# Regrouping the rounds of routed experts: (0,1), (2,3), (4,5), (6), (7) in place of (0), (1,2), (3,4), (5,6), (7)

**Profiler page.** How to read it: one execution, slowest core, us unless ns; L and a number is a source line. 1 busy time by engine, 2 the same in 40 slices (tenths; PEclk the granted TensorE clock), 3 DMA queues, 4 the chain that set the end, 5 groups by cost and what they waited for, 6 DMA issues and landing times.

```text
span 1140.8 us, 18431 instructions
## 1 busy us (share of the span) xinstructions
PE 933.5 (82%) x6018; PEld 584.7 (51%) x6018; DVE 820.2 (72%) x2014; ACT 713.2 (63%) x1209; POOL 455.2 (40%) x420
## 2 busy tenths in 40 slices
PE   4196898988996799998999999999787968885660
PEld 2053454545553456655556666665565635662440
DVE  3756275779778888786897899889787668762442
ACT  5668374795886776677878675696745376441220
POOL 1324233254235653374334633551531384333323
PEclk9598898989997999999999999999999989997885
DMA  5476401010011202323451345555367855877763
GB/s 204 150 212 210 153 20 56 19 57 1 2 56 61 93 20 72 104 86 90 124 151 36 104 125 161 154 183 156 104 194 213 265 182 176 241 247 234 242 208 103
DMA packets 103001, 150.25 MB, mean 132 GB/s; under 512 B 8435, under 2 KB 75507, under 8 KB 102907
## 3 DMA queue, kind: packets, MB, share of 16 engines
q1 hardware_dynamic: 96763, 132.29, 37.9%
q0 software_dynamic: 6144, 16.79, 4.7%
HBM read 104.48 MB, written 44.56 MB: 131 GB/s over the span
## 4 chain that ended last, share of the span: by engine, by line
PE 49%; DVE 14%; DMA 13%; ACT 10%; issue 6%; POOL 5%; SPq 2%; POOLq 0%; DVEq 0%; ACTq 0%
PE bank L757 15%; PE bank L758 14%; PE bank L759 14%; DMA xs<-sorted_x 4%; DMA yg<-sorted_y,row 3%; DMA downw<-down_dram 2%; DVE X L1739 2%; DMA gu_dram<-dt 2%; PE bank L775 2%; PE bank L1024 1%; PE bank L897 1%; POOL sorted_x L1896 1%; POOL hTl L1847 1%; POOL dt L1878 1%; SPq L642 1%
## 5 line engine op out<-in xcount | busy, mean ns | idle before, releaser
L1847 POOL TENSOR_TENSOR hTl<-sg,hTh 128x512 f16<-128x512 f32 (+1 forms) x88 | 110.0, 1251 | 268.5 <-ACT hTh L1167 268.3
L757 PE MATMUL bank<-yTh,Wh 128*128 128x512 f16 x256 | 101.8, 398 | 28.0 <-POOL yTl L1839 24.7
L757 PE MATMUL bank<-Wh,hTh 128*128 128x256 f16 (+1 forms) x352 | 98.2, 279 | 11.2 <-POOL hTl L1847 11.0
L1912 POOL DMA_INDIRECT yg<-sorted_y,row x64 | 68.1, 1064 | 96.6 <-DVE fin L1545 53.6
L758 PE MATMUL bank<-yTl,Wh 128*128 128x512 f16 x256 | 101.3, 396 | 0.0
L759 PE MATMUL bank<-yTh,Wl 128*128 128x512 f16 x256 | 101.1, 395 | 0.0
L758 PE MATMUL bank<-Wl,hTh 128*128 128x256 f16 (+1 forms) x352 | 98.0, 278 | 0.0
L759 PE MATMUL bank<-Wh,hTl 128*128 128x256 f16 (+1 forms) x352 | 97.8, 278 | 0.0
L757 PE MATMUL bank<-xTh,Wh 128*128 128x512 f16 (+1 forms) x224 | 86.0, 384 | 10.2 <-ACT sg L1160 5.5
L1160 ACT ACTIVATE sg<-bank 128x512 f32<-128x512 f32 (+1 forms) x88 | 52.4, 597 | 66.3 <-PE bank L759 57.0
L758 PE MATMUL bank<-xTl,Wh 128*128 128x512 f16 (+1 forms) x224 | 85.5, 382 | 0.0
(11 more groups left out here) (255 smaller groups left out, 2827.4 us busy)
## 6 DMA issues: line engine op xcount, KB each, us to landing
guw<-gu_dram SPq DMA_DIRECT2D x99, 352.0 KB, 3.7
downw<-down_dram SPq DMA_DIRECT2D x99, 176.0 KB
xs<-sorted_x SPq DMA_DIRECT2D x52, 256.0 KB
sorted_y<-ys SPq DMA_DIRECT2D x47, 256.0 KB, 3.5
sorted_x<-ys SPq DMA_DIRECT2D x2, 3072.0 KB, 15.7
pj<-in_wpack_dram SPq DMA_DIRECT2D x5, 996.5 KB, 4.8
xa<-in_x_dram SPq DMA_DIRECT2D x8, 512.0 KB, 4.0
mix<-in_x_dram SPq DMA_DIRECT2D x16, 256.0 KB, 3.4
```

What stands on the lines that cost most here:

```text
L757: pe.matmul(dst, lhs[0], rhs[0], start=first, stop=False, skip_group_check=True)
L1847: pool.tensor_tensor(hTl[0:m, n % HR, :], sg[0:m, n % SR, :], hTh[0:m, n % HR, :], ALU.subtract).then_inc(h_lo, 1)
L1912: pool.indirect_dma_start(out=yg[g % NG][:], out_offset=None, in_=sorted_y[r % 2][0:tiles_in(r) * P, :], in_offset=at, bounds_check=tiles_ ...
```

**Timings so far.**

| what | before |
|---|---|
| time, median of 3 runs | 1136.4 us |
| span of the profiled execution | 1140.8 us |
| TensorE (PE) busy | 933.5 us, 82% |
| VectorE (DVE) busy | 820.2 us, 72% |
| ScalarE (ACT) busy | 713.2 us, 63% |
| GpSimd (POOL) busy | 455.2 us, 40% |
| mean granted TensorE clock | 0.927 of full |
| DMA queue of the hardware ring | 132.29 MB, 37.9% of 16 engines |

**Task.**

```python
x = L0_attn_x                                                        # (2, 2048, 256)
x = _layernorm(x + _L0_attn_ref(x, w_qkv, w_swiglu, w_out))          # cumulative exp(k) mean, SwiGLU of width 1024
x = _layernorm(x + _L0_ffn_ref(x, ...))                              # base + shared + 6 routed low-rank experts, top 2
x = _layernorm(x + _L1_attn_ref(x, in_proj, gate_proj, out_proj, conv, dt, A, B, C, D))
                                                                     # causal conv of 4, state scan s = d*s + b, gate
x = _layernorm(x + _L1_ffn_ref(x, gate_weight, w_gate, w_up, w_down, sw_gate, sw_up, sw_down))

def _L1_ffn_ref(...):            # 8 experts of width 176, top 2, and a shared one of width 352
    scores = softmax(x @ gate_weight.T)
    topk_w, topk_idx = top_k(scores, 2);  topk_w = topk_w / sum(topk_w)
    g = silu(einsum('th,efh->tef', x, w_gate)) * einsum('th,efh->tef', x, w_up)
    expert_out = einsum('tef,ehf->teh', g, w_down)
    return einsum('te,teh->th', cw, expert_out) + swiglu_mlp(x, sw_gate, sw_up, sw_down)
```

**Change tried.** The entries of `ROUNDS` are changed: three rounds of two units come first and two rounds of one unit last. The number of tiles is 99 in both (15 for a round of one unit, 23 for a round of two), in 52 pairs. Which of the two sorted sets a unit uses, and which scatter the load of a unit's tokens into a reused buffer waits for, follow from `ROUNDS`. The order of all engines' steps and the banks are given anew. No step's own work is changed. The order of PE is shown whole; those of the other engines and the banks are left out.

```diff
--- before.py
+++ after.py
@@ -45,7 +45,7 @@
 NG = 3
 NX = 1
 NT = 4
-ROUNDS = [(0,), (1, 2), (3, 4), (5, 6), (7,)]
+ROUNDS = [(0, 1), (2, 3), (4, 5), (6,), (7,)]
 MAXT = 24
 FH = F1 // 2
 
@@ -135,55 +135,55 @@
 
 
 ORDER = {
-    "PE": ("AAAAAAAAAAAAAHHHAAHHHAAAAAAAHHAHHHHHAHAAHHHHHHHHHHHHHAAHHAAAAAAAHHAHHHAHAHAHHHHHHHKHKHHKKHHKKHHHAAKA"
-            "AKAAHAHAHAHHLAHLHHLAHALHAHLHHLHKKHHLHLHLHKKLHHKHKHHHKLKHHLHHHLHHALHRHRAHLAKKAHRRRRKARLHARLHRARLHKHAK"
-            "AHKHHALRKRLKHHAHARHAHHLRHQHHLLHLLLHLHHHHHLLRHHLLAHRRRAHHHHAAALAHAHARRHLARHHHLAHHLHHALAAHKKMHLHLHLHHH"
-            "HMMKHKMHMMHMMLLMHHKHKLHHHKQKHHHHHAHAHHHAAARRHAMRRRRKKHMAKRRHMKHRAMKRAMHKAHHMMKHMKRRHAMHMARHAHMHRMHMH"
-            "MHLHMLMMLHLMLMLHMMHMHMHLMMRHLHHLLAHRRRAMHMAHAHMAHLAHRRAHMARHLMAMHHHMLAHMHMLHAHAMMAMHLHMLMHLHLKKHMHMM"
-            "HKMHMHKHMLLHMMKMKMLHHKQHKHHMHMMHMHMHHHRRMMHMHMHKMRRKHRKHMHRMHMKHMKMHKRHRHMKRMHRMKHMHMHHMHMHMRHMHLMLR"
-            "MMLRLMLMRMLMMMMHRLMLLMLMMRRRMKKHLLMMLLMMMRRMMMRMLMMMMHMHMLLLMMMMKMMKMMMLLMMLMMMHHMQMMMMHMMHMHMMMKMMK"
-            "MHMHKMKMMMMHHMMMMMHHHMRRMMHRRRRMMRRMRRMHMMRRRMHRMMMHMMMMMMMRMMMMMMRRRMMMMMMMMRRMMRMMMHHMQMMMMHHMMHMM"
-            "MHMMHMMMHHMMMMMMMMMMMMMMMMMMMMMMMMMMMMMMMMMMMMMMMMMMMMMMMMMM"),
...
+    "PE": ("AAAAAAAAAAAAAHHHAAHHAAAAAAAHHAHHHHHAHHAAHHHHHHHHHHHHHAAHHAAAAAAAHHAKKHHAKAAKHHHHHHHHKHHKHHHHKKHHHHAA"
+            "HHHHAAAAAAAKKHHAKKLHALHAAKHKHLLHKKHLHHLHHHHRRLRRRLHRLHHHLHAARHAAAAAAHALHARRRHLHAHHAALHHRHLRHHHLRHLHL"
+            "HLRHHHRHHRRLLRHHHHHLKKHRKKRHHRHKKHHQHHHHKKHAAHHHAAAAAAHHHHHKKHHKAKHHHAKHKHHAHMAAKKMHHHMLMHLHHMLMHMLM"
+            "MLRRLMHMRMRLMMRLLRLAAHMHMHAAAAAAAMHRMHMARHLRAHRAAMHMLHMHMHLKMHKHMHLHRMMRHMMHLRHLHLMHLRMHMHMMHRHRRMHR"
+            "LLMHMHHMHKKMHLHRMRHKHMKMRMHMHKKQHHMMHMHMHMHHHMMHMHMHMHHHMHMAKKHHKKMHHHKHKMHALLMMHKKMHHHMMHHHMAMHMAMA"
+            "MLARRALARMAMLMRLMAMRRMLMLMLRMMHLRAHRMAAMHRMMKKLLMMMRRMLMMRLMRMMMLMMMMRMMMLLLMMMRRRMMMMMLLMLRRMMMRMMM"
+            "MQKKHHHHHHMKMKMKKHHHHHHHHHHMHHMMHHMHHMMMHMMHHHHMMHMHMHMLLMMMLLMLMLMMMHLKMMKMLMMHLHMLMKMKMMMHLLKMLKML"
+            "MMMHMMHKKLMMMHHLLLMMMMMHRRLLMLMMMMRRQMMMRRHHMMHHHRHMRHHHRHRMMMHHMMRMMMRRRMMMMMMMMMMRMMMMMMRRRMMMMMMR"
+            "RMMMRMMMHQHHMMHHHMMHMMHHMMMMMMMMMMMMMMMMMMMMMMMMMMMMMMMMMMMM"),
...
 }
-BANKS = ("2345672345672345672345672345672354673254673254673254673254637254637254637245672346572346572364573264"
...
+BANKS = ("2345672345672345675624376254376524736524736254736254736254763254763257632576325476325347625347623476"
...
```

More of the change, by code:

```diff
@@ L147 @@
[L147 to L156, removed]
-            "MMMMMMMMMMMMMMMMMMMMMMMMMMMMMMMMMM"),
@@ L158 @@
[L158 to L177, removed]
-}
@@ new lines @@
+    "ACT": ("AAAWWWWWWWWAAAAAWAAAAAWWWWWWWWAAAAAAWWWWAAAAAAWWWWWWWWAAHHHAAAHHAAAWAAAAWHHHWHAHHAWAAAHHWHAHHAAAWAAA"
+            "HHHAAHHAAAAAAAAAAKKHHAKAAAAHHHHHHKAKHHKHAAAAAAHHHAAHHAAAAAAAAAAKKHHKLALHKHAKAAKLALLLHHALLAAALLHLARRH"
+            "AALHRHRRRRLRHRRLLRHLLALLALLLLLLLLAALAALAALAAAARRRHRHLRRRRRRLRLAHHRRRRRHHLLRRRRAAHLLRRHLAHARHRHRRAHHR"
+            "HAAAHALLAAHHKKRHLRKHHHKKRKHHHAHAHAAHHAAAAHHKKHHAAAAKHHKHHKHKAMAAAAMHMLMALHMLLMAMLALMAMHALRLRLALARRML"
+            "MMLLHHLLMMHRRRRRRRAARMLLLLLLALAAAAAALLLLLAAALMMHRMRRHHMLLRRLRRARHMRHRALLAAAMMMHHLLKMRRRRKRHMHLLRRRMM"
+            "RHMLMRRHHRRMAHMRMRHMRMHAAAHMLLAMAAMHMHHMKLRHHMRKHMKMKMRMHMMHMHMHMHMMHHMMMHHMMAKKHHHHKMKHHMKHLKMMLAMH"
+            "MMHHMAHMHAMAMAAMLLARRALLAARRMAMLMLRRLMLLLMLRRRLMRLMRRMRMLLMLLHLLALRRMMLRLRLRLRLRRLMRLRLRMRRMRRKRKARA"
+            "AALRMMMMLLMRRMMLLMMMRRLLMMMMLMMRRRMMMAMMMMMLLMRRMLMMMAAARMAMMAHKHHMMKKKHHMHHHHHHMHHMMHMHHMMMMMHHHMMM"
+            "HMHMLLMMMLLLMLLLMLLLMMMHKMLMKMMLMLLMLLMLLLLKLLLLLLLMMMMHLLLKMKLLMKMMMMLLMHLLMMMLMMMMMRRLLHMHHMMMMLRR"
+            "RRMMMRRRRHMMRHRHHMRHHRRHRRMRRRRRMMRMRRRRMRRRMMMRMMRMMRMMRMRMMMMRRMMMMRMMMMMMMRRMMMMMMRHHMMMHHMHHMMMM"
+            "MMMMMMMMMMMMMMMMMMMMMMMMMMMMMMMMMM"),
@@ new lines @@
+    "DVE": ("WAAAWWWWWWWWWWAWWAWWWAAAAAWAAWAAAAWAWWWWAWWWAAWWHHWWWHAWAHHWAAAAHAAAWAAHAAHAWHHWWAHAAHKKKKKHAKKAHKAA"
+            "AAAKAAHKKHAAAHAKAHKKKKHHKAKHKKAAHHKKKKKKKHAKKAKKLAAAALHAKAKALAAKAKKKAKALKKLLHLRLRLHLHLLRLRLRRARLRRLR"
+            "ARRARLRLLHLHHLAHRLLALRLRLLRLHLARARLRLRLRLRHLRARRARHRARARARLLARLHALRALAHALHLKKRKLLRRRHRKKRHRKKHLRKHLR"
+            "KLKHKRRKRHHQKQQHKAKKKHKAAHLRHKKKKKHKKKKHKKKKHAAHKKAMAAAAKAKKMAKAKMAMLALKAMKAMLHLHMLHMLHLRLRLLLLRMMLM"
+            "LRHRMARLRKRRAMRARRLRLRLHHKKKKLLMMHLMRAHARLLRLALMRHAAALLALMMMLHLLALMRLRMRMRRLMRHRARRLRARHMRRLRLRMALMR"
+            "MALAHALHLRKRRMLLMRHRHKMRMRHKKHKLLKRLMHRLMKMRMRKRRHHKAQHMQMQMKMKKHKHMMHMKMKKKKHKMKMAKKHKKKKHHMKLKMLAK"
+            "KKMKEKEHHEKMMKEHEHEMEEMEEMEHKMEEKKLLRRLKKLLLRMRMRMLLRLMRLRLALRMRMRMRLMRARLELEELAAAAMRMEEHHERERLRLMLM"
+            "EERKRARAALLRMMMLRMLRLLRMLRMLRMMLLRLRLMMMRLRMRMRLRALMLMMLRLARRRLLRMMMALRLRMALARRLMLMRMRMRKQMQQMKHKLKK"
+            "HERMEKKHKKKKKHHKKHEMEHMMMHMMMMEEHHEHEEMEMHEMEEEMEHLLMKMKMKELMLKLLKMMLMLMLKLMLLMLMLKELMHHLKKLLKKLLMMM"
+            "MLEEELLLELKLMMMLMLKLELMLKLKLKLMMMKEKELEKLLLKMLMEMMLLRREHLLEHHLMLMMMLEQRMQMQREMRRHRHRRHRLRRHRHRREERME"
+            "RREEMMHHEMEERMRERMMMRRERMRMRMMRERRMRRMMMREREMMRMMRRRMRMRMMRREEMERRMMMERRERMEMQEQMEQEEHEHREEHMMMHHMEM"
+            "EEMMEMEEMMEMEEEEMEEMMMMMMMMMMMMMMMMMMMEEEEEEEEEEEEE"),
@@ new lines @@
+    "POOL": ("AAAAAAAAAHHAAAHHHHHHAAAAAHHAKAAHHHHHHAAAAAKHHAKAHAHHKAAAHAAHHLLLLAAAHLHRRRRHLLRHLHRRHLHRAHAAAKARHHHQ"
+            "QHQQQHQKQQHQQKQHQQAQHQAQHAHHKAAHAAAHHAKLLLLAHAHLHLRRRRHLLRHRHRRLHAHAAARAHHHHQQQQQHQKQQHQQKQHQQQHQQHH"
+            "HEEEEKEEEEHHEAEEEKAAEEEHELLLLERRRRLRLRLLRRLRAAAAQQQQQQQQQQHQQQHQQQHKHEHEEHEHHEEEEEHHEEEEKHLLLLEEEELL"
+            "ELLKLHEHHQQQQQQQQHEEEEEHHEEERRRRREEREERRREEEEEQQQQQQQQEEEEHHHEEEEEEEEEEEEEEE"),
+    "SP": ("AWZWWWWWAWWWWWXWAXWXWXWXZXTZXXAZZTAZZTAZTZZEDDGGGAMMGGMGGZDMDYTGGDDMYGZZGMDDYAGGMDDYGGMDDYGGDMDYGGZM"
+            "TDDYGGMDDYZZGGMDDYGGDDYGDDMYDYMGZGMTGGMDDYEEGGMDDYGGMDDYGGZZMDDYGGMDDYGGMDDYGGDMDYGGMDDYGGDDYMDDYGGG"
+            "DDYDYMMEGGMEGGDMDYZGGTMDDYGGDMDYGGDMDYGGEMZDDYEGGMDDYGGMDDYGGMDDYGGMDDYDDYGGGDEDYZDEYMMGGZMGGMDDYGGM"
+            "DDYGGMDDYEGGMDDYEGGMDDYDDYDYDGGGDYMEMEGGZMGGDMDYGGDMDYGGEDMDYGGEDMDYGGDMDYDDYDYYE"),
+}
@@ new lines @@
+BANKS = ("2345672345672345675624376254376524736524736254736254736254763254763257632576325476325347625347623476"
+         "5274254762543762536746725637267457432432463267435657624356453475236527534267542365367236425346256734"
+         "6752463275463543654237426374265374265346253253357357473534756257367464725732573264734672546327524762"
+         "3574637263236262673637236326326732567325746523765237632567325467546752435726457326475367532645726547"
+         "6246327546325467354263572463572643576435764325742642352626572436575232752652327272265265656375637256"
+         "3726735267356273452467524524536724536724536724536724536724536724536725437625437542742364356724526742"
+         "6452452537523762375375375754754623754623746372546357435726543726537427462746527462374623574623574623"
+         "574623462572346572346572346572346572346572346572")
```

**Forecast.** TensorE with its fixed step order was taken to bound the time first, then, once unit 7 is ranked, the last round's chain. The sum 1136.4 + 25 - 8 - 3 gave about 1150 us, range 1124 to 1172.

**Effect.** Run time went up by 1.5%.

With the new rounds the kernel took 1154.03 us (median of 4 runs, 1149.37 to 1154.62), and before 1136.68 us (1132.63 to 1138.45). The ratio is 1.0148, with a 95% interval of 1.0116 to 1.0181: slower, by 17 us. The two profiled executions lie 11.6 us apart (spans of 1140.8 and 1152.4 us), since the one of before was itself above its median, at 1142.7 us; what follows accounts for those 11.6.

What follows compares the result with a forecast made beforehand.

Steps and rivals of the forecast that it cites:

- The 22 expert steps that now lie ahead of the last ranking: On TensorE ahead of the last Q: 22 M steps, 4.5 pairs at 5.6 us each, cost about 25 us.
- Idle time takes up 8 us of it: TensorE from 850 to 1000 us: of 27 us idle, 8 us were let absorb part of the moved M steps' cost.
- The 25 steps: Before the change, 25 M steps of units 5 and 6 ran while unit 7 was ranked and scattered, a wait that remains.
- The 10.7 to 20.7 us: Unit 7's last scatter, issued at 1034.3 us before the change, was said to take 10.7 to 20.7 us to land.
- The last round starts at 1048.5 us and lasts 68.9 us for 8 pairs: Unit 7's round: first load at 1048.5 us, last result at 1117.4, 8.6 us a pair; the 68.9 us would remain.
- The relieved tail: End of the kernel: with one unit's gathers in it and not two, it may give back 3 us.
- The faster side, 1126 us: M fills nearly all idle time, unit 7's ranking keeps its place, tail pairs take 7.6 us: about 1126 us; faster, chance 0.24.

**Why the prediction was right, and on what wrong ground.**

**The cause.** The kernel is slower because the new order of the dense steps (all steps but those of the routed experts) brings unit 7 to its routing logits 36.5 us later, at 1029.3 us and not at 992.8, and the last round can only start behind them. With all work of the routed experts taken out of both kernels, unit 7's logits still came 30.1 us later in the new order (952.2 against 922.1 us); with two thirds of the experts' matmuls taken out, 32.9 us later, and the kernels took 1135.0 and 1122.2 us. About 26 of the 36.5 us are given back, since fewer pairs of older units stand between the ranking and the last round: from the logits to the first load of the last round it was 49.5 us before and 23.8 us after, and 48.5 us when 22 of those steps were put back behind the ranking in the kernel after. From that load to the end hardly anything changed, 98.4 and 99.3 us. Grouping and order changed together, and no run has one without the other; what is shown is that the delay comes without the routed experts' work.

**The time, 1150 us in a range of 1124 to 1172.** Measured: 1154.0 us. Slower was forecast, with 0.60, and slower it was. That the size fits is luck. The sum had 25 - 8 = 17 us of delay for unit 7's ranking, nothing given back between it and the last round, and 3 us off the tail. Measured were 36.5 us of delay of unit 7's logits, 25.7 us given back, and 0.9 us more at the tail.

**The 22 expert steps that now lie ahead of the last ranking cost 25 us of TensorE.** The price was taken from the last round, 5.6 us of TensorE a pair. As busy time it is about right, and as a cost it is wrong. TensorE had indeed been busy 23.3 us longer when it counted for the last ranking (879.4 against 856.1 us, with 130 more matmul records). But with those 22 steps put behind the ranking in the kernel after, that count came only 6.9 us earlier, its busy time up to there fell by 12.0 us, and the kernel took 1175.0 us. The dense steps of unit 7 pass through VectorE, ScalarE and GpSimd and leave TensorE room between them; the expert steps there cost a third of their own time, by the estimate of some 20 us of work. What was taken for the main cost was the better place for them.

**Idle time takes up 8 us of it.** The prediction looked at the idle time from 850 to 1000 us and let the moved steps fill some of it. TensorE's idle time ahead of that count grew, from 143.1 to 152.6 us, and the growth lies elsewhere: from 600 to 800 us, where units 4 and 5 pass the second mixer side by side, TensorE idled 34.7 us and not 8.0.

**The 25 steps were hidden in a wait that remains.** In the kernel before these steps of older pairs, behind the last ranking, took longer than the scatter they were to hide in. The first load of the last round went out directly behind one of their weight loads, 8.1 us after the last scatter was issued. With unit 7's row numbers ready 17.6 us earlier there, it did not come earlier (1049.2 against 1042.4 us), though that edit also delayed the older pairs. In the kernel after the scatter alone holds it: 12.5 us lie between row numbers and first load, 18.1 before. The 10.7 to 20.7 us that the prediction read as the scatter's landing belong to two large fills at 103 us; in the kernel after the first load went out 2.5 us after the last scatter was issued. The sum does not use them.

**The last round starts at 1048.5 us and lasts 68.9 us for 8 pairs.** The load at 1048.54 us was its second; the first was at 1042.35 us. So 68.9 us was the time of 7 pairs, and 8 pairs took 75.1 us from first load to last store, and 75.9 us in the kernel after. That the last round keeps its length held.

**The relieved tail gives back 3 us.** It gave nothing: from the first load to the end it was 99.3 us after, 98.4 before. The DMA share did fall from 0.81 to 0.66 between 1050 and 1100 us; in the same stretch the granted TensorE clock fell from 0.88 to 0.74.

**The faster side, 1126 us.** This rival needed unit 7's ranking to keep its place. In the kernel after it did not, and no run here has the new rounds with the old order of the dense steps, so whether the rounds could pay in another order is open.

**Where in the new order the delay arises** is read from the orders and traces and was not tried by itself. With the routed experts' steps left out of the count, VectorE's last step of the first mixer, unit 7's, is number 600 of 948 in the order of before and number 690 in that of after; on TensorE it is number 437 and 460 of 605. In the traces GpSimd gives the last part of unit 7's first-mixer result (`yTl`) 99 us later. Its timeline in the kernel before has it at 682 us:

```profile
682.15 1.15 POOL L1839 TENSOR_TENSOR yTl<-kqv,yTh 128x512 f16<-128x512 f32 x1 [0.40 <-ACT yTh L1146]
```

In the kernel after it is at 781 us:

```profile
781.25 1.15 POOL L1839 TENSOR_TENSOR yTl<-kqv,yTh 128x512 f16<-128x512 f32 x1 [1.03 <-ACT yTh L1146]
```

TensorE takes it up at once, as its timeline of the kernel after shows (in brackets: its idle time before, and what ended it):

```profile
782.55 0.38 PE L757 MATMUL bank<-yTh,Wh 128*128 128x512 f16 x1 [2.18 <-POOL yTl L1839]
```

The hidden layers run in one fixed order, in which the first-layer one of unit 7 stands ahead of the shared expert of unit 4, and unit 6's second mixer reuses the buffer that this shared expert reads. ScalarE has filled it by 773 us in the kernel before, by its timeline:

```profile
772.00 0.59 ACT L1197 ACTIVATE xTh<-bank 128x512 f16<-128x512 f32 x1
```

In the kernel after its timeline shows that 77 us later:

```profile
848.64 1.08 ACT L1197 ACTIVATE xTh<-bank 128x512 f16<-128x512 f32 x2
```

The next marks on this path are unit 6's logits (934 against 860 us) and unit 7's (1029 against 993). In the two kernels without the routed experts the same two steps of GpSimd start at 660.1 and at 734.1 us, 74.0 us apart. The switches of ScalarE's tables are not the cause: there are 119 loads in each kernel.

**What to carry to other kernels.**

Where all engines follow fixed orders, a regrouping of late work can come with a new order of everything else, and the price can come from there. Follow the milestone that gates the end (here the last unit's logits) in both traces, and cut the late work out of both, before charging the delay to the steps that moved. More steps of an engine ahead of a milestone are not yet a cost: here 22 of them held it up by 6.9 us where the chain to it passed through other engines, and put 26 us more between row numbers and last round (39.0 and not 12.5 us) where they stood behind it.

**What the hardware showed unexpectedly.**

With two of three matmuls of the routed experts' products left out, the kernel before gained only 11.7 us, 1122.2 against 1133.9 us in the same series. Its tail ran TensorE at the lower level of its clock. Busy times of that kernel near its end (PE, PEld, DVE, ACT and POOL with their instructions, then the granted clock, the DMA share and GB/s):

```profile
1050.00:1100.00 50.00, 22.82 (x84) 11.57 (x84) 21.14 (x60) 12.80 (x27) 12.04 (x14) 0.50 0.75 231
```

In the uncut kernel the same stretch has 188 matmul records, busy for 32.5 us, at a granted clock of 0.88; here 84 records took 22.8 us, at 0.50, which is the 1.2 GHz level of its two: 0.27 us a matmul and not 0.17, so that less work took not much less time. The Trainium skill, "TensorE: Matmul & The Clock Gate", Part 1, calls the half rate the default, which activity releases; this row agrees.

A table load on ScalarE takes 1.28 us, in the timeline of the kernel after where two units' second mixers alternate:

```profile
684.44 1.28 ACT L1234 ACT_TABLE_LOAD   x1
685.73 0.63 ACT L1234 ACTIVATE dt<-dt 128x512 f32<-128x512 f32 x1
686.38 1.28 ACT L1229 ACT_TABLE_LOAD   x1
```

The Trainium skill, "ScalarE: Activation LUTs", What ACT_TABLE_LOAD costs, gives 1283 ns for the load, which the rows bear out, and 1380 ns more for a drain at every switch. No such gap stands in these rows: the switch from L1234 to L1229 costs the 1.28 us alone.
